# A graph network kernel: an earlier split on VectorE, and two matrix rows of the next step begun ahead of its vector

## The chip, the cores and the metric

One core of a Trainium2 chip runs the whole kernel. The metric is the device time of one execution in microseconds (us); a measurement is the median of several executions.

## What is computed

Two residual layers over a graph of 6,250 nodes with 48 features and 206,250 directed edges (cut to what matters):

```python
edge_index = jnp.stack([src, dst])
h = jnp.maximum(_layernorm(x), 0.0)
# layer 0: a gated sum over edges
gate = silu(edge_attr @ W1.T + b1) @ W2.T + b2            # edge_attr: 206250 x 40
gate = gate + jnp.sum(emb[z[src]] * (emb[z[dst]] @ adaptW.T), -1, keepdims=True)
msg = gate * h[dst] * (cw(distances) * node_mult[dst])[:, None]
agg = segment_sum(msg, src) / clip(segment_sum(node_mult[dst], src), 1e-8)
x = x + layernorm(h + agg) * gamma + beta
# layer 1: five steps of a propagation, w = dinv[row] * dinv[col]
h0 = jnp.maximum(_layernorm(x), 0.0); h = h0
for _ in range(5):
    h = 0.2 * segment_sum(w[:, None] * h[row], col) + 0.8 * h0
return x + h
```

## The kernel before

**Sizes.** The nodes are padded to 49 tiles of 128 (TILES). Edges are padded to 1,616 chunks of 128. Layer 0 handles them in 101 steps (PAIRS) of two batches of 8 chunks each; each batch is compressed to 256 kept places and each step works on 512 of them (SPAN).

**The middle stage** does two things interleaved, each engine running the same order written out by hand (`over_all`). One is the matrix of edge counts between nodes for layer 1: 25 blocks of 8 turns. In a turn VectorE makes one-hot tensors (L1101, L1103, L1106, then `c_one`), TensorE multiplies them (L952, L958), and ScalarE copies the counts to fp8 (L888, `c_took`). At the last turn of a block SP waits for all the copies, stores the block to `counts_d` (L804), and waits for the store to complete (L807) before it goes on. The other thing is the steps of layer 0. Each step i has four points k = 0 to 3, and a block holds five steps, j = 0 to 4, so 20 points on 8 turns. By POINTS, turn 0 carries k = 0, 1, 2 of j = 0; turn 1 carries (0, 3), (1, 0); turn 2 (1, 1 to 3); turn 3 (2, 0), (2, 1); turn 4 (2, 2), (2, 3), (3, 0); turn 5 (3, 1), (3, 2); turn 6 (3, 3), (4, 0), (4, 1); turn 7 (4, 2), (4, 3). An engine does its own part of a turn first, then those points. Block 0 stands alone, a loop of 9 passes holds blocks 1 to 18 two by two, block 19 follows, and the last five blocks overlap with the tiles of layer 0's end.

**A step's attributes** are fp32 numbers that TensorE takes as three bf16 parts. `raw[b]` (two buffers) gets them by DMA; SP issues it for step i + 6 at k = 3 of step i, after ScalarE has copied step i + 4 (L814, `f_raw`). The split on VectorE, in k = 0 of step i for step i + 4, is two instructions: L1116 `rest_e = raw - upper half of raw` (`f_rest`) and L1120, the third part `rest_e - upper half of rest_e`, into `parts` (`f_low`). ScalarE copies the first and second parts and some factors in k = 1 (L904 to L906, `f_fa`). VectorE's k = 1 compares places (L1124, `f_hot`). TensorE's k = 0 is the move of step i + 3 (L963 to L966, `f_move`), which reads `parts`; k = 1 holds the ranks of step i + 1 (L976 to L981, `f_rank`), the features (L971) and the gate (L1016); k = 2 the hidden layer (L1024). VectorE's k = 3 is the tail (L1134 to L1163): it waits for the ranks, then for the gate, and its results let POOL scatter the rows (L852). In this kernel there is one buffer of rests, so a split also waits until ScalarE has copied the step before.

**Layer 1** (`with_matrix` of the last block): each of 5 steps is a product of the stored count matrix with the vector `u_hl`, which holds the high and low fp16 halves side by side, in two copies that alternate. The matrix streams through a ring of 7 buffers (RING), one matrix row of 49 tiles, 0.8 MB, in each; a step is 7 rounds of 7 rows. Rows of a round go in two parts, 4 rows into PSUM bank 0 and 3 into bank 1 (PARTS = ((0, 4), (4, 3))). TensorE does 49 products for a row (L1517) and counts `d_free`, upon which SP reloads the buffer (L1426, `d_in`). ScalarE copies the low half (L1487), VectorE adds and updates (L1591 to L1601, counted in `d_dve`, five for each part), and after the last part of a step it signals `d_u`. TensorE waits for `d_u` before it begins the next step:

```python
for it in range(STEPS):
    pe.wait_ge(d_u, it + 1)
    with pe.Fori(0, ROUNDS) as r:
        ...
```

Of the kernel before, what the change touches and what calls it, by code (L numbers as in the profile page):

```python
# [8 lines left out]
P = 128  # L9
# [54 lines left out]
def gnn_kernel(nc, x, src, dst, dist, attr_r, attr_t, mult_n, types, w1t, b1, w2e, emb, emb_t, adapt_t, gamma, beta,  # L64
               edge_pairs, dst_rows, dst_heads, dst_rounds, mult_rows, out):
    ctx = ExitStack()
    with ctx:
        stage = [ctx]

        def sb(name, shape, dt=F32):  # L70
            return stage[0].enter_context(nc.sbuf_tensor(name, shape, dt))
# [448 lines left out]
        with ExitStack() as both:  # L520
# [209 lines left out]
            hot = spare[:, firsts[3]:firsts[4]].bitcast(BF).rearrange("p (n a e k) -> p n a e k", n=2, a=BATCH, k=2)  # L730
            raw = spare[:, 0:firsts[1]].rearrange("p (n c r) -> p n c r", n=2, r=R)
            raw_up = spare[:, 0:firsts[1]].bitcast(BF).rearrange("p (n c r x) -> p n c r x", n=2, r=R, x=2)[:, :, :, :, 1]
            rest_e = spare[:, firsts[1]:firsts[2]].rearrange("p (c r) -> p c r", r=R)
            rest_up = spare[:, firsts[1]:firsts[2]].bitcast(BF).rearrange("p (c r x) -> p c r x", r=R, x=2)[:, :, :, 1]
            parts = spare[:, firsts[2]:firsts[3]].bitcast(BF).rearrange("p (n c r) -> p n c r", n=2, r=WIDE)
            low_b = sb("low_b", [P, 8], BF)
            src_hot = sb("src_hot", [P, 8, P], BF)
# [15 lines left out]
            def every(q, b, n):  # L753

                return q * (n // 2) + (n // 2 if b else n)

            def inside(i, d):

                return not isinstance(i, int) or 0 <= i + d < PAIRS
# [116 lines left out]
            @block.scalar  # L876
            def _(act):
                def turn(b, slot, first, t):
                    n = b * TURNS + t
                    if t == 0 and not first:  # L880

                        act.wait_ge(c_free, b)
                    for h in range(2):
                        act.wait_ge(c_cnt, n * 2 + (h + 1))
                        act.sem_inc(s_mark, 1)
                        for i in range(2):
                            w0 = t * WPT + i * 8
                            last = nc.scalar.activation(full[:, slot, h, :, w0:w0 + 8],  # L888
                                                        counts[:, i, 0:8 * TILES].rearrange("p (w t) -> p t w", w=8),
                                                        ACT.Copy, scale=UNIT, saturate=False)  # L890
                        last.then_inc(c_took, 1)

                def point(i, b, k):
                    if k == 0 and inside(i, 0):
                        act.wait_ge(f_ej, i + 1)
                        if not (isinstance(i, int) and i < 2):
                            for s in range(2):
                                act.wait_ge(f_put[s], i * 32 - 32)
                        nc.scalar.activation(outrow[:, b, :, H:2 * H + G + 1], early[:, b], ACT.Copy).then_inc(f_late, 1)  # L899
                    if k == 1 and inside(i, 4):  # L900
                        act.wait_ge(f_rest, i + 5)
                        if not (isinstance(i, int) and i < -2):
                            act.wait_ge(f_move, i + 3)
                        nc.scalar.activation(parts[:, b, :, 0:R], raw_up[:, b], ACT.Copy)  # L904
                        nc.scalar.activation(parts[:, b, :, R:2 * R], rest_up, ACT.Copy)
                        nc.scalar.activation(parts[:, b, :, 3 * R:WIDE], facts[:, at((i + 4) * (2 * BATCH), 2 * BATCH), :], ACT.Copy).then_inc(f_fa, 1)  # L906
                    if k == 2 and inside(i, 3):
                        act.wait_ge(f_move, i + 4)
                        if not (isinstance(i, int) and i < -1):
                            act.wait_ge(f_h, i + 2)  # L910
                        nc.scalar.activation(chosen[:, 1 - b, :], bank_a[0:WIDE, :], ACT.Copy).then_inc(f_ev, 1)
                    if k == 3 and inside(i, 2):
                        act.wait_ge(f_h, i + 3)
                        if not (isinstance(i, int) and i < -1):
                            act.wait_ge(f_gate, i + 2)
                        nc.scalar.activation(hid[0:H, :], ps_h[0:H, :], ACT.Silu, bias=b1s[:]).then_inc(f_hid, 1)
                    if k == 3 and inside(i, 1):
                        act.wait_ge(f_prod, i + 2)
                        nc.scalar.activation(run16[:], ps_rank[:, :, 2, :], ACT.Copy).then_inc(f_run, 1)
                        act.wait_ge(f_m1, i + 2)  # L920
                        if not (isinstance(i, int) and i < 1):
                            act.wait_ge(f_late, i)
                        nc.scalar.activation(early[:, 1 - b, :, H:H + G], ps_feat[:, :, H:FEAT], ACT.Copy)
                        nc.scalar.activation(early[:, 1 - b, :, H + G:H + G + 1], moved[:, 1 - b, :, 2:3], ACT.Copy).then_inc(f_ej, 1)

                def tile_point(i, k):
                    if k == 0 and i + 1 < TILES:
                        act.wait_ge(g_tr, i + 2)
                        if i >= 0:
                            act.wait_ge(g_ei, i + 1)  # L930
                        for h in range(2):
                            last = nc.scalar.activation(src_hot[:, 4 * h:4 * h + 4, :], ps_src[h], ACT.Copy)
                        last.then_inc(g_trc, 1)
                    if k == 1:
                        if 1 <= i:
                            act.wait_ge(g_agg, i)
                            nc.scalar.activation(agg[:, i - 1, :], ps_agg, ACT.Copy).then_inc(g_out, 1)

                act.wait_ge(s_load, 16 * (len(loads) + 5))
                over_all(act, turn, point, tile_point)  # L940
# [133 lines left out]
            def _(dve):  # L1074
# [12 lines left out]
                def pairs(values, n, width):  # L1087
                    return values.rearrange("p (w k) -> p w k", k=2).unsqueeze(2).to_broadcast([P, n, width, 2])
# [4 lines left out]
                def turn(b, slot, first, t):  # L1093
# [13 lines left out]
                                               pairs(e_mult[k][:, bass.ds(col, WPT)], half, TILES), ALU.mult)  # L1107
                    last.then_inc(c_one, 1)

                def point(i, b, k):  # L1110
                    if k == 0 and inside(i, 4):
                        dve.wait_ge(f_raw[b], every(i + 4, b, 16))
                        if not (isinstance(i, int) and i < -3):
                            dve.wait_ge(f_fa, i + 4)
                            dve.wait_ge(f_low, i + 4)
                        V.tensor_tensor(rest_e, raw[:, b], raw_up[:, b], ALU.subtract).then_inc(f_rest, 1)  # L1116
                        if not (isinstance(i, int) and i < -2):
                            dve.wait_ge(f_move, i + 3)
                        dve.wait_ge(f_rest, i + 5)
                        V.tensor_tensor(parts[:, b, :, 2 * R:3 * R], rest_e, rest_up, ALU.subtract).then_inc(f_low, 1)  # L1120
                    if k == 1 and inside(i, 4):
                        if not (isinstance(i, int) and i < -2):
                            dve.wait_ge(f_move, i + 3)
                        V.tensor_tensor(hot[:, b], cols_b[:].unsqueeze(1).to_broadcast([P, BATCH, ROOM, 2]),  # L1124
                                        pairs(flat[:, bass.ds((i + 4) * (2 * BATCH), 2 * BATCH)], BATCH, ROOM), ALU.is_equal).then_inc(f_hot, 1)
                    if k == 3:
                        if inside(i, 1):
                            dve.wait_ge(f_rank, i + 2)
# [251 lines left out]
        with ExitStack() as st:  # L1380
# [122 lines left out]
            @block.tensor  # L1503
            def _(pe):
                def with_matrix():
                    for it in range(STEPS):
                        pe.wait_ge(d_u, it + 1)
                        with pe.Fori(0, ROUNDS) as r:
                            n = r + it * ROUNDS
                            for k, (j0, nj) in enumerate(PARTS):  # L1510
                                pe.wait_ge(d_bank[k], n + 1)
                                for j in range(j0, j0 + nj):
                                    wide = 2 * H + (1 if it == 0 else 0)
                                    pe.wait_ge(d_in[j], n * 16 + 16)
                                    pe.sem_inc(s_mark, 1)
                                    for t in range(TILES):
                                        last = nc.tensor.matmul(ps_u[k][:, j - j0, 0:wide], ring[:, j, t * P:(t + 1) * P],  # L1517
                                                                u_hl[:, it % 2, t, 0:wide], start=(t == 0), stop=(t == TILES - 1))
                                    last.then_inc(d_free, 1)

                def over_edges():
                    for p in range(L1PASSES):
# [171 lines left out]
```

## Time and profile before

| | |
|---|---|
| median of 3 runs | 2406.2 us (2404.22 to 2410.39) |
| the profiled execution's own time | 2411.98 us |
| its span, first to last instruction | 2410.1 us |
| busy: TensorE, VectorE, ScalarE, POOL | 1749.5, 1568.3, 833.0, 577.6 us |
| mean granted clock of TensorE | 0.841 |
| middle stage with the loop of steps | about 290 to 1400 us |
| layer 1, first to last product of the matrix | 1836 to 2390 us |

Busy time is the time in which instructions ran; TensorE's clock is granted as a share of full speed, 1.00 being 2.4 GHz and 0.50 being 1.2 GHz. A timeline row gives an instruction's start, its duration, its engine and line, and, in brackets, how long the engine had been idle before it and what released it.

### The profile page before, as it was taken

The page shows a single profiled execution, that of the slowest core. Times are in us where ns is not written, and L with a number is a line of the kernel's source. Part 1 is how long each engine was busy: PE and PEld are TensorE (multiplying, and loading weights), DVE is VectorE, ACT ScalarE, POOL GpSimd, SP SyncE. Part 2 cuts the span into 40 slices and gives each one's busy share as a digit, 9 for nine tenths or more (in the row PEclk, how much of TensorE's full clock was granted, in tenths as well). Part 3 has the DMA queues.
Part 4 walks back from the last instruction along what each step waited for, and adds up shares of the span by engine and source line. Part 5 has one row for each costly group of instructions (what it writes and reads, how often), then busy time and mean ns, then how long its engine had stood idle before and what let it go on. Part 6 is the DMA issues. An engine that isn't in the chain of part 4 may idle for free. (4 is left out here: it accounts for less than half of the span.)

```text
span 2410.1 us, 75586 instructions
## 1 busy us (share of the span) xinstructions
PE 1749.5 (73%) x30045; PEld 1529.7 (63%) x30045; DVE 1568.3 (65%) x3183; ACT 833.0 (35%) x1964; POOL 577.6 (24%) x519
## 2 busy tenths in 40 slices
PE   1302288787877878787878876767535999999996
PEld 1300166666666666666666665666535999999996
DVE  4634988787888878788878967878785222222223
ACT  0113165555555555555555643333321000000000
POOL 2872024343434333343334440000000000000000
PEclk9999988888888788788788965565657999999998
DMA  7991022222223222222223213332316999899996
GB/s 217 389 209 44 19 79 93 85 86 91 84 86 113 85 91 92 85 93 85 83 85 93 94 71 114 110 101 91 109 46 246 364 339 375 335 376 342 346 361 206
DMA packets 150818, 386.49 MB, mean 160 GB/s; under 512 B 63773, under 2 KB 65341, under 8 KB 150317
## 3 DMA queue, kind: packets, MB, share of 16 engines
q1 hardware_dynamic: 133716, 345.96, 41.8%
q0 software_dynamic: 16848, 36.97, 4.6%
q8 instruction: 181, 2.97, 0.5%
q14 instruction: 73, 0.60, 0.1%
HBM read 280.67 MB, written 102.19 MB: 159 GB/s over the span
## 5 line engine op out<-in xcount | busy, mean ns | idle before, releaser
L852 POOL DMA_INDIRECT by_tile<-outrow,sidx x404 | 446.7, 1106 | 786.7 <-ACT outrow L899 501.8
L1517 PE MATMUL ps_u<-u_hl,ring 128*128 128x96 f16 (+1 forms) x12005 | 540.3, 208 | 71.2 <-DVEq L1578 57.1
L1517 PEld LDWEIGHTS ps_u<-u_hl,ring 128*128 128x128 fp8e4 x12005 | 538.9, 98 | 72.6 <-issue 72.6
L888 ACT ACTIVATE full<-counts 128x392 fp8e4<-128x392 f32 x800 | 354.3, 495 | 649.1 <-PE counts L952 634.0
L952 PE MATMUL counts<-hot_tile,hot_low 64*128 64x49 f16 x6400 | 276.2, 195 | 270.9 <-DVE hot_mult L1106 229.0
L952 PEld LDWEIGHTS counts<-hot_tile,hot_low 64*128 64x128 f16 x6400 | 231.9, 102 | 363.1 <-issue 208.5
L1103 DVE TENSOR_TENSOR hot_low<-cols,e_low 128x2048 f16<-128x2048 f16 x200 | 243.8, 1219 | 0.0
L958 PE MATMUL ps_tot<-hot_mult,hot_low 128*128 128x98 f16 x3200 | 224.8, 234 | 0.0
L1591 DVE TENSOR_TENSOR t_sb<-ps_u,low_sum 128x192 f32<-128x192 f32 x70 | 23.2, 331 | 294.7 <-ACT low_sum L1487 294.7
L1106 DVE TENSOR_TENSOR hot_mult<-hot_tile,e_mult 128x784 f16<-128x784 f16 x400 | 207.4, 560 | 0.0
L1487 ACT ACTIVATE low_sum<-ps_u 128x192 f32<-128x192 f32 x70 | 21.8, 312 | 533.2 <-PE ps_u L1517 533.2
L958 PEld LDWEIGHTS ps_tot<-hot_mult,hot_low 128*128 128x128 f16 x3200 | 189.6, 112 | 10.1
L965 PEld LDWEIGHTS bank_a<-win 128*126 128x126 bf16 x1616 | 140.1, 166 | 12.1 <-issue 6.7
L965 PE MATMUL bank_a<-win 128*126 128x128 bf16 x1616 | 139.3, 251 | 0.0
L1016 PE MATMUL bank_b<-w2s,hid 49*128 49x48 f32 x808 | 126.5, 303 | 0.0
L1101 DVE TENSOR_TENSOR hot_tile<-cols,e_tile 128x784 f16<-128x784 f16 x200 | 111.9, 559 | 20.0 <-issue 19.4
L1124 DVE TENSOR_TENSOR win<-cols_b,place 128x2048 bf16<-128x2048 bf16 x101 | 123.1, 1219 | 0.0
L1016 PEld LDWEIGHTS bank_b<-w2s,hid 49*128 49x128 f32 x808 | 113.2, 214 | 7.5
L607 PE MATMUL rank<-keep,below 128*128 128x202 f16 x8 | 4.3, 535 | 128.2 <-DVE keep L649 128.2
L1024 PE MATMUL bank_d<-chosen,w1x 120*48 120x512 bf16 x303 | 95.2, 428 | 0.0
L1134 DVE CAST moved<-bank_e 128x12 f16<-128x12 f32 x101 | 16.9, 168 | 116.1 <-PE bank_e L981 116.1
L1116 DVE TENSOR_TENSOR win<-win 128x640 f32<-128x640 f32 x101 | 82.6, 818 | 9.1 <-DMA win<-in_attr_r 7.0
(287 smaller groups left out, 2541.2 us busy)
## 6 DMA issues: line engine op xcount, KB each, us to landing
ring<-counts_d SPq DMA_DIRECT2D x245, 784.0 KB, 5.9
counts_d<-full SPq DMA_DIRECT2D x50, 784.0 KB, 4.8
win<-in_attr_r SPq DMA_DIRECT2D x101, 320.0 KB, 3.1
by_tile<-zrows SPq DMA_DIRECT2D x14, 1848.0 KB, 19.4
win<-by_tile SPq DMA_DIRECT2D x98, 264.0 KB, 2.9
by_tile<-outrow,sidx POOLq DMA_INDIRECT x404
dwin<-by_dst SPq DMA_DIRECT2D x101, 60.0 KB
by_dst<-drow SPq DMA_DIRECT2D x1, 2940.0 KB, 21.0
```

Of the source, the lines that this page charges most:

```text
L852: pool.indirect_dma_start(by_tile[c // 2][:, :], bass.IndirectOffsetOnAxis(ap=sidx[:, b, c:c + 1], axis=0), outrow[:, b, c, :], None).then ...
L888: last = nc.scalar.activation(full[:, slot, h, :, w0:w0 + 8], counts[:, i, 0:8 * TILES].rearrange("p (w t) -> p t w", w=8), ACT.Copy, scal ...
L952: last = nc.tensor.matmul(counts[:, w // 8, (w % 8) * TILES:(w % 8 + 1) * TILES], hot_low[edges, t % 2, w // 2, :, w % 2], hot_tile[edges, ...
L958: nc.tensor.matmul(ps_tot, hot_low[:, t % 2, w // 2, :, w % 2], hot_mult[:, t % 2, w // 2, :, :, w % 2], start=False, stop=False)
L965: nc.tensor.matmul(bank_a[0:WIDE, BANDS[k]:BANDS[k] + ROOM], parts[:, b, k, :], here[:, k // 2, :, k % 2], start=False, stop=False)
L1016: last = nc.tensor.matmul(ps_gate[:, c, :], hid[:, c * P:(c + 1) * P], w2s[:], start=True, stop=True)
L1024: last = nc.tensor.matmul(ps_h[0:H, :], w1x[:, h, :], chosen[0:3 * R, b, :], start=(h == 0), stop=(h == 2))
L1101: V.tensor_tensor(hot_tile[:, t % 2], columns(half, TILES), pairs(e_tile[:, bass.ds(col, WPT)], half, TILES), ALU.is_equal).then_inc(c_key, 1)
L1103: V.tensor_tensor(hot_low[:, t % 2], columns(half, P), pairs(e_low[:, bass.ds(col, WPT)], half, P), ALU.is_equal)
L1106: last = V.tensor_tensor(hot_mult[:, t % 2, :, k], hot_tile[:, t % 2], pairs(e_mult[k][:, bass.ds(col, WPT)], half, TILES), ALU.mult)
L1124: V.tensor_tensor(hot[:, b], cols_b[:].unsqueeze(1).to_broadcast([P, BATCH, ROOM, 2]), pairs(flat[:, bass.ds((i + 4) * (2 * BATCH), 2 * BA ...
L1517: last = nc.tensor.matmul(ps_u[k][:, j - j0, 0:wide], ring[:, j, t * P:(t + 1) * P], u_hl[:, it % 2, t, 0:wide], start=(t == 0), stop=(t = ...
```

## The change

The split moves from k = 0 of step i (for step i + 4) to k = 2 of step i (for step i + 5), with two buffers of rests; the first one is done at the start. Its waits are written for the new place. In layer 1, from the second step on, TensorE waits for the updates of all rounds but the last, does the first 42 of 49 products of rows 0 and 4 (one in each PSUM bank), and waits for `d_u` only then. The rest of the step is in the former order.

```diff
-            rest_e = spare[:, firsts[1]:firsts[2]].rearrange("p (c r) -> p c r", r=R)
-            rest_up = ...
+            rest_all = [spare[:, firsts[1]:firsts[2]], sb("rest_1", [P, 2 * BATCH * R])[:]]
+            rest_e = [part.rearrange("p (c r) -> p c r", r=R) for part in rest_all]
+            rest_up = [...]
@@ scalar, k == 1
-                        nc.scalar.activation(parts[:, b, :, R:2 * R], rest_up, ACT.Copy)
+                        nc.scalar.activation(parts[:, b, :, R:2 * R], rest_up[b], ACT.Copy)
@@ vector
+                def split(q, x):
+                    dve.wait_ge(f_raw[x], every(q, x, 16))
+                    if not (isinstance(q, int) and q < 2):
+                        dve.wait_ge(f_fa, q - 1)
+                        dve.wait_ge(f_low, q - 1)
+                    V.tensor_tensor(rest_e[x], raw[:, x], raw_up[:, x], ALU.subtract).then_inc(f_rest, 1)
+                    if not (isinstance(q, int) and q < 2):
+                        dve.wait_ge(f_move, q - 1)
+                    dve.wait_ge(f_rest, q + 1)
+                    V.tensor_tensor(parts[:, x, :, 2 * R:3 * R], rest_e[x], rest_up[x], ALU.subtract).then_inc(f_low, 1)
+
                 def point(i, b, k):
-                    if k == 0 and inside(i, 4):
-                        dve.wait_ge(f_raw[b], every(i + 4, b, 16))
-                        if not (isinstance(i, int) and i < -3):
-                            dve.wait_ge(f_fa, i + 4)
-                            dve.wait_ge(f_low, i + 4)
-                        V.tensor_tensor(rest_e, raw[:, b], raw_up[:, b], ALU.subtract).then_inc(f_rest, 1)
-                        if not (isinstance(i, int) and i < -2):
-                            dve.wait_ge(f_move, i + 3)
-                        dve.wait_ge(f_rest, i + 5)
-                        V.tensor_tensor(parts[:, b, :, 2 * R:3 * R], rest_e, rest_up, ALU.subtract).then_inc(f_low, 1)
+                    if k == 0 and isinstance(i, int) and i == -LEAD:
+                        split(0, 0)
                     if k == 1 and inside(i, 4):
                         ...
+                    if k == 2 and inside(i, 5):
+                        split(i + 5, 1 - b)
@@ tensor, layer 1
+                    def products(it, n, j, j0, k, t0, t1):
+                        wide = 2 * H + (1 if it == 0 else 0)
+                        for t in range(t0, t1):
+                            last = nc.tensor.matmul(ps_u[k][:, j - j0, 0:wide], ring[:, j, t * P:(t + 1) * P],
+                                                    u_hl[:, it % 2, t, 0:wide], start=(t == 0), stop=(t == TILES - 1))
+                        return last
+                    def begin(it, n, k, j0):
+                        pe.wait_ge(d_bank[k], n + 1)
+                        pe.wait_ge(d_in[j0], n * 16 + 16)
+                        products(it, n, j0, j0, k, 0, TILES - RING)
+                    def row_group(it, n, k, j0, nj, begun):
+                        if not begun:
+                            pe.wait_ge(d_bank[k], n + 1)
+                        for j in range(j0, j0 + nj):
+                            first = TILES - RING if begun and j == j0 else 0
+                            if not first:
+                                pe.wait_ge(d_in[j], n * 16 + 16)
+                                pe.sem_inc(s_mark, 1)
+                            products(it, n, j, j0, k, first, TILES).then_inc(d_free, 1)
                     for it in range(STEPS):
-                        pe.wait_ge(d_u, it + 1)
-                        with pe.Fori(0, ROUNDS) as r:
-                            (the loop over parts and rows)
+                        if it == 0:
+                            pe.wait_ge(d_u, 1)
+                        else:
+                            pe.wait_ge(d_dve, (it * ROUNDS - 1) * 10)
+                            for k, (j0, nj) in enumerate(PARTS):
+                                begin(it, it * ROUNDS, k, j0)
+                            pe.wait_ge(d_u, it + 1)
+                            for k, (j0, nj) in enumerate(PARTS):
+                                row_group(it, it * ROUNDS, k, j0, nj, True)
+                        with pe.Fori(1 if it else 0, ROUNDS) as r:
+                            for k, (j0, nj) in enumerate(PARTS):
+                                row_group(it, r + it * ROUNDS, k, j0, nj, False)
```

## Rows read from the trace of the kernel before

**Rows 1.** Busy time by stretch: us, PE, PEld, DVE, ACT, POOL, PEclk, DMA share, GB/s.

```profile
1000.00:1100.00 100.00, 77.28 (x1085) 62.14 (x1085) 79.72 (x159) 53.34 (x134) 39.13 (x36) 0.83 0.29 94
...
2000.00:2050.00 50.00, 50.00 (x1147) 50.00 (x1144) 11.69 (x36) 2.20 (x7) 0.00 (x0) 1.00 0.99 376
```

**Rows 2.** Timeline of TensorE, layer 1, steps 2 to 5 (start, duration).

```profile
1949.44 106.60 PE L1517 MATMUL ps_u<-u_hl,ring 128*128 128x96 f16 x2401 [3.60 <-DVEq L1603]
2059.48 107.81 PE L1517 MATMUL ps_u<-u_hl,ring 128*128 128x96 f16 x2401 [3.44 <-DVEq L1603]
2170.71 106.81 PE L1517 MATMUL ps_u<-u_hl,ring 128*128 128x96 f16 x2401 [3.42 <-DVEq L1603]
2280.92 109.25 PE L1517 MATMUL ps_u<-u_hl,ring 128*128 128x96 f16 x2401 [3.41 <-DVEq L1603]
```

**Rows 3.** Timeline of ScalarE, copies of part 0 early in step 2.

```profile
1959.57 0.33 ACT L1487 ACTIVATE low_sum<-ps_u 128x192 f32<-128x192 f32 x1 [13.40 <-PE ps_u L1517]
...
1974.58 0.33 ACT L1487 ACTIVATE low_sum<-ps_u 128x192 f32<-128x192 f32 x1 [8.29 <-PE ps_u L1517]
```

**Rows 4.** Busy time by stretch, start of step 2.

```profile
1949.40:1951.60 2.20, 2.16 (x28) 2.19 (x29) 0.00 (x0) 0.00 (x0) 0.00 (x0) 0.50 0.53 213
```

**Rows 5.** The chain that ended last, a later round of step 5.

```profile
2314.13 15.19 PE ps_u L1517 x343
```

**Rows 6.** Waits, 1003 to 1114 us: total, times, longest.

```profile
DVE moved L1134 <- PE bank_e L981: 11.4, 5, 3.6
...
DVE early L1153 <- PE bank_b L1016: 3.7, 5, 1.6
```

**Rows 7.** Timeline of VectorE in the same pass of the loop.

```profile
1007.31 0.82 DVE L1116 TENSOR_TENSOR win<-win 128x640 f32<-128x640 f32 x1
...
1057.11 0.16 DVE L1134 CAST moved<-bank_e 128x12 f16<-128x12 f32 x1
...
1059.40 0.56 DVE L1101 TENSOR_TENSOR hot_tile<-cols,e_tile 128x784 f16<-128x784 f16 x1
...
1061.97 0.82 DVE L1116 TENSOR_TENSOR win<-win 128x640 f32<-128x640 f32 x1
...
1063.56 1.22 DVE L1124 TENSOR_TENSOR win<-cols_b,place 128x2048 bf16<-128x2048 bf16 x1
...
1071.19 0.83 DVE L1116 TENSOR_TENSOR win<-win 128x640 f32<-128x640 f32 x1 [1.38 <-DMA win<-in_attr_r]
...
1080.14 0.17 DVE L1134 CAST moved<-bank_e 128x12 f16<-128x12 f32 x1 [3.56 <-PE bank_e L981]
```

**Rows 8.** Ring loads issued from 2050 to 2056 us.

```profile
DMA to landing us min/median/max: 5.5/5.7/6.9
```

**Rows 9.** Timeline of SP's DMA issues: stores of counts, attribute loads.

```profile
1002.89 2.14 SPq L804 DMA_DIRECT2D counts_d<-full  x2
...
1011.31 0.35 SPq L814 DMA_DIRECT2D win<-in_attr_r  x1
...
1068.30 0.35 SPq L814 DMA_DIRECT2D win<-in_attr_r  x1
...
1115.50 1.43 SPq L804 DMA_DIRECT2D counts_d<-full  x2
...
1124.32 1.27 SPq L814 DMA_DIRECT2D win<-in_attr_r  x1
```

**Rows 10.** Timeline of TensorE in the same pass.

```profile
1013.74 0.63 PE L966 MATMUL bank_a<-zero_b 128*126 128x512 bf16 x1
...
1018.57 0.61 PE L952 MATMUL counts<-hot_tile,hot_low 64*128 64x49 f16 x16
...
1062.19 0.60 PE L952 MATMUL counts<-hot_tile,hot_low 64*128 64x49 f16 x16 [1.77 <-DVE hot_mult L1106]
...
1066.46 0.25 PE L981 MATMUL bank_e<-hot_place,below 128*128 128x200 f16 x1
...
1075.58 0.84 PE L952 MATMUL counts<-hot_tile,hot_low 64*128 64x49 f16 x16 [2.97 <-DVE hot_mult L1106]
```

More of the change, by code:

```diff
@@ L732, in gnn_kernel @@
             raw_up = spare[:, 0:firsts[1]].bitcast(BF).rearrange("p (n c r x) -> p n c r x", n=2, r=R, x=2)[:, :, :, :, 1]
-            rest_e = spare[:, firsts[1]:firsts[2]].rearrange("p (c r) -> p c r", r=R)
-            rest_up = spare[:, firsts[1]:firsts[2]].bitcast(BF).rearrange("p (c r x) -> p c r x", r=R, x=2)[:, :, :, 1]
+            rest_all = [spare[:, firsts[1]:firsts[2]], sb("rest_1", [P, 2 * BATCH * R])[:]]
+            rest_e = [part.rearrange("p (c r) -> p c r", r=R) for part in rest_all]
+            rest_up = [part.bitcast(BF).rearrange("p (c r x) -> p c r x", r=R, x=2)[:, :, :, 1] for part in rest_all]
             parts = spare[:, firsts[2]:firsts[3]].bitcast(BF).rearrange("p (n c r) -> p n c r", n=2, r=WIDE)
@@ L1506, in with_matrix @@
                     for it in range(STEPS):
-                        pe.wait_ge(d_u, it + 1)
-                        with pe.Fori(0, ROUNDS) as r:
-                            n = r + it * ROUNDS
+                        if it == 0:
+                            pe.wait_ge(d_u, 1)
+                        else:
+                            pe.wait_ge(d_dve, (it * ROUNDS - 1) * 10)
                             for k, (j0, nj) in enumerate(PARTS):
[L1511 to L1519, printed above, removed]
+                                begin(it, it * ROUNDS, k, j0)
+                            pe.wait_ge(d_u, it + 1)
+                            for k, (j0, nj) in enumerate(PARTS):
+                                row_group(it, it * ROUNDS, k, j0, nj, True)
```

## The prediction, made before the change was run

> **What bounds the kernel now.** I read the stretches first, then the timelines. Two stages matter. In the middle stage (layer 0's edges, some 290 to 1400 us) no engine is full: VectorE is busy 80 of 100 us, TensorE 77, at a granted clock between its two levels [rows 1]. They take turns at waiting. In layer 1 (1836 to 2390 us) TensorE is busy without a break [rows 1] except at the four changes of the step [rows 2].
>
> Layer 1: a round of 7 matrix rows takes 15.01 us (two starts of ScalarE's copy of part 0, 1959.57 and 1974.58 [rows 3]), so a row of 49 products takes 2.14. At each change TensorE idles for 3.60, 3.44, 3.42 and 3.41 us, 13.9 in all, while VectorE finishes the last part. Then the clock stands at half, 1.2 GHz [rows 4]. The four steps last 430.5 us [rows 2] where 4 x 7 x 15.01 = 420.3 is the undisturbed time: 10.2 lost. In step 5 the six later rounds take 15.19 each [rows 5], 1.1 us that has nothing to do with the start, so 9.1 is the price of the low clock.
>
> Middle stage: the loop body is two blocks. In the pass at 1003 to 1114 us VectorE waits for TensorE 11.4 us ahead of the tails (for the ranks) and 3.7 in them (for the gate) [rows 6], and 1.4 for a load of attributes [rows 7]: 16.5 in all, about half in each block. Its pieces, by start to start in [rows 7]: a turn (L1101 to L1106) 2.6; the split 1.6; the place comparison (L1124) 1.1 (1.22 busy, less the overlap with its successor that the rows show). Its tail of a step (k = 3), 2.3 to 2.4, lies between the starts 1057.11 and 1059.40. A block holds 8 turns and 5 of each of the others.
>
> **The change in layer 1.** It moves 2 x 42 products of the next step ahead of the wait for d_u. They read columns that rounds 0 to 5 finished. Their cost is 84 x 2.14/49 = 3.67 us, a little more than the gap of 3.4 to 3.6, so d_u has come when they are done. Bank 0 is free at once. Bank 1 is freed by VectorE's first add, 0.7 us or so into the gap, before row 4 wants it at +1.84. Nothing is added to TensorE's work. The new wait is d_in of slot 4, which used to be asked for four rows later. That slot is freed two rows (4.3 us) before the step ends, and a ring load lands 5.7 us after its issue, 6.9 at most there [rows 8]: there at +1.4 to +2.6, against +1.84. So 0 to 0.8 us of waiting per change; I take 0.4. TensorE waits only 0.4 us, so I expect the clock to stay up, as it does in step 1 without a pause. Gain: 13.9 + 9.1 - 4 x 0.4 = 21.4 us. If the clock fell anyway it would be 12.3; with no slot wait, 23.0.
>
> The rule that speaks against this: a stretch of 50 us moves 376 GB/s [rows 1], and TensorE's pace of 0.803 MB per 2.14 us asks for 375. The Trainium skill's page "DMA: Bandwidth & Descriptors", section "Where 436 GB/s comes from", puts the limit of loads from HBM at some 358 GB/s for a core; by that the closed gaps would only turn into waits for the ring. The trace stands above that figure for 50 us on end, so the rule gets a small chance.
>
> **The change in the middle stage.** Each split (L1116, L1120) has the same two instructions, and no DMA is added or moved on SP's or POOL's queue. Only its place on VectorE changes: split(q) leaves k = 0 of step q - 4 for k = 2 of step q - 5. In a block of 8 turns the splits were at turns 0, 1, 3, 4, 6 and are now at 0, 2, 4, 5, 7. What was hoped for is plain: at turns 2 and 4 it now stands ahead of the tail, where VectorE waits for the ranks, and the turns after the tail (2, 5) and turn 4 come 1.6 us earlier relative to what precedes them. Two waits come along.
>
> First, f_move >= q - 1: the second half of the split now waits for the move of step i + 3, which TensorE does in the same step's k = 0. At turn 4 in the pass shown I replay it to about 1.3 us, ending 0.8 us ahead of the ranks, which VectorE would await there anyhow: it costs nothing of itself, and the hoped-for filling of that wait is gone. Ahead of the tails at turns 2 and 7 the move has long been done.
>
> Second, f_raw at turn 0. The attributes of that split are loaded by SP at the previous block's last point (k = 3), behind the store of the counts, for whose completion SP waits. In the pass shown the last turn of a block ends on VectorE at 1057.1 (call it T), the load is issued at 1068.30 (T + 11.2) [rows 9], and it lands at T + 14.1, where L1116 starts after 1.4 us of waiting [rows 7]. In the order of before, VectorE comes to it after the tail, turn 0, split, comparison, turn 1 and a tail: T + 12.7. In the new order it comes after split, tail, turn 0 and comparison: T + 1.6 + 2.4 + 2.6 + 1.1 = T + 7.7. It stands 6.4 us. Behind it in VectorE's queue are turn 1, and so TensorE's turn 1, and the tail of the block's first step.
>
> What that leaves, second block of a pass. TensorE now idles 3.6 us ahead of turn 0 (VectorE's split comes between its turn 7 and turn 0), where it was 1.77, and drops to the low clock there instead of before turn 2 as now (2.97 us idle; both in [rows 10]). The stall hides behind a slow turn 0, move and ranks. Then turn 1 ends at T + 14.1 + 1.6 + 2.6 = T + 18.3, tail and turn 2 follow at T + 23.3. In the kernel before, turn 2 ends at T + 18.3 already (TensorE takes it up at 1075.58 [rows 10]), but then VectorE waits until 1080.14 [rows 7] for slow ranks. In the new order the ranks at full clock come 3.3 us after turn 2 (from TensorE's turn 0 at 1062.19 to the last rank product's end at 1066.71 [rows 10], less 1.4 for the move that turn 2 doesn't have, plus 0.2 for the signal): T + 26.6 against T + 23.0 now. The second gap (1.6 for the gate) vanishes, and the splits behind that tail are done already. Waits of the block: 6.4 for the load, 0.3 and 1.3 ahead of the tails, 0.3 twice for the gate, 8.6 against 8.2 now: +0.4. If TensorE instead drops ahead of turn 1, the ranks are 1.4 later: +1.9. I take +0.8.
>
> First block (after the loop's jump): turn 0 ends at 1007.31, the comparison at 1008.4; the load was issued at 1011.31 [rows 9] and lands 2.9 later, at 14.2, as the move ends, 1014.37 [rows 10]. Split to 1016.0, turn 1 to 1018.6. TensorE was free for turn 1 at 1018.57 [rows 10]: level. With the later waits shortened in one place (2.2 to 0.6) I get 8.7 against 8.3 now, and up to +1.3 where the load follows the store by 8.8 us instead of 8.4 (1115.50 to 1124.32, [rows 9]). I take +1.0.
>
> Blocks 1 to 18 are nine passes, block 19 follows: 9 x (1.0 + 0.8) + 1.0 = +17.2 us. Bounds: every old wait for the ranks absorbed, the stalls alone remaining, gives -2.7 a pass, -24 in all; the low clock met at its worst gives 1.3 + 1.9 a pass and some following of it, +33.
>
> After a pause of 3.6 us the rows show the clock at 0.50 [rows 4]. What the stall does to the clock is the mechanism of the +33. The Trainium skill's "TensorE: Matmul & The Clock Gate", section "HAM oscillation — how this bites in real kernels", describes it: each burst begins at the low clock because of the wait ahead of it; by that the longer stall would cost every block.
>
> **The sum.** The profiled execution took 2411.98 us, 1.9 of it outside the span of 2410.1; the median of the three runs is 2406.2, 0.24% less. I apply the difference to the median: 2406.2 + 17.2 - 21.4 = 2402.0 us.
>
> **Rivals.** (1) The waits in the middle stage are absorbed: splits fill the rank waits and the stall at turn 0 only replaces them; the stage is level within 5 us, and the time is 2406.2 - 21.4 = 2385. For it: VectorE's amount of work is unchanged and it has 16.5 us of waits a pass to trade. Against: the ranks follow the stalled turn. Chance 0.26. (2) The other side: the f_raw stall costs its bound. TensorE starts turn 1 at the low clock and the turns behind it follow: +33 - 21.4 = 2418. It decides from 0.8 + 1.0 growing beyond 3.2 us a pass. Chance 0.20. (3) Layer 1 gives less: the clock drops all the same (12.3, 2411), or the ring binds: at the mean that its 245 loads of 0.803 MB make over the 554 us of the stage now, 355 GB/s, nothing would be gained (2423); at the 376 of the stretch read nothing is lost. Chance 0.16 for both. By the page's 358 GB/s the loads would take 549 us, an estimate, and the gain would be some 5. (4) That the change does nothing: its layer 1 part can't, unless slot 4 lands after +3.7; 0.02, held in (3). My own forecast: 0.38.
>
> **Numbers.** The likeliest is 2402, its own range 2395 to 2410. The range runs from a little below rival 1 to rival 2: 2382 to 2418. Some 0.3%, 7.2 us, is what a measurement of this kernel can tell from no change. Faster by more: all of rival 1 and a third of mine, 0.39. Slower by more: most of rival 2 and a part of rival 3, 0.23. Between: 0.38.
>
> **What would show it.** Layer 1: TensorE's idle time at the four changes falls from 3.4 to 3.6 to under 1 us, the windows after them show full clock, the steps take 105 to 106 us, and the stage is some 21 us shorter. Any wait of L1517's rows is for the ring. Middle stage: L1116 waits for the attribute load in nearly every block, 5 to 6 us, some 100 us in all where single microseconds were; L1134's wait for ranks shrinks from the 11.4 us a pass to 5 or so; L1120 waits for the move about a microsecond at turn 4; the time from one jump to the next, 112.6 by two stores (1002.89 and 1115.50, [rows 9]), grows by 1 to 3. I am wrong if the load lands earlier relative to turn 0 than I replayed, or if TensorE's clock through a pass differs from today's by more than the one drop I moved.

## The result, and the profile after

The changed kernel is slower: 2426.7 us (median of 7 runs, 2418.1 to 2433.3) against 2408.6 for the kernel before (also 7 runs), a ratio of 1.0081 (95% interval 1.0060 to 1.0101). One of the seven runs of the kernel before, at 2935.7 us, was a slow one and is left out of the ratio. The forecast was 2402, between 2382 and 2418. Its profiled execution took 2431.2 us with a span of 2429.5, 19.4 more than before.

The span splits in two. TensorE's first product of layer 1 starts 38.0 us later than before (1873.75 against 1835.76), and layer 1 from there to its last product takes 535.9 us instead of 554.4. So what lies ahead of layer 1 costs 38.0 and layer 1 gives 18.5. The 38.0 lie in the loop of steps: its nine passes, from the store of block 0 to the store of block 18, take 1046.8 us (328.77 to 1375.55) where they took 1008.8 (331.57 to 1340.41).

**Layer 1.** Timeline of TensorE after the change (start, duration, idle time before), to be held against [rows 2]:

```profile
1873.75 242.41 PE L1515 MATMUL ps_u<-u_hl,ring 128*128 128x97 f16 x5403 [57.08 <-DVEq L1605]
2116.45 97.35 PE L1515 MATMUL ps_u<-u_hl,ring 128*128 128x96 f16 x2220 [0.28 <-issue]
2214.79 5.70 PE L1515 MATMUL ps_u<-u_hl,ring 128*128 128x96 f16 x126 [1.00 <-issue]
2221.29 5.71 PE L1515 MATMUL ps_u<-u_hl,ring 128*128 128x96 f16 x127 [0.80 <-issue]
2227.28 77.81 PE L1515 MATMUL ps_u<-u_hl,ring 128*128 128x96 f16 x1770 [0.28 <-issue]
2305.45 19.82 PE L1515 MATMUL ps_u<-u_hl,ring 128*128 128x96 f16 x449 [0.36 <-DMA ring<-counts_d]
2325.48 5.73 PE L1515 MATMUL ps_u<-u_hl,ring 128*128 128x96 f16 x127 [0.21 <-issue]
2331.48 78.22 PE L1515 MATMUL ps_u<-u_hl,ring 128*128 128x96 f16 x1783 [0.27 <-issue]
```

The four gaps of 3.4 to 3.6 us are gone: the first row runs through the end of step 1, all of step 2 and a piece of step 3. New short pauses stand elsewhere, 3.2 us in all, and only one has a releaser: 0.36 us for a ring load. It comes after 9646 products, which is four steps of 2401 and 42 more, so it is the wait for slot 4 at the last change of a step. The busy time by stretch at the first change of a step, against [rows 4], where the clock was 0.50:

```profile
1983.00:1986.00 3.00, 3.00 (x71) 2.98 (x69) 0.86 (x4) 0.29 (x1) 0.00 (x0) 1.00 0.96 376
1986.00:1990.00 4.00, 4.00 (x94) 4.00 (x92) 1.06 (x4) 0.00 (x0) 0.00 (x0) 1.00 0.92 318
...
2000.00:2050.00 50.00, 49.98 (x1143) 49.87 (x1140) 13.26 (x42) 1.87 (x6) 0.00 (x0) 1.00 0.99 382
```

Full clock all the way, and 382 GB/s from memory over 50 us.

**Middle stage.** Waits of VectorE from 300 to 1460 us (total, times, longest):

```profile
DVE rest L1116 <- DMA win<-in_attr_r: 70.3, 10, 7.9
DVE win L1116 <- DMA win<-in_attr_r: 62.9, 10, 7.6
DVE moved L1140 <- PE bank_e L982: 33.7, 23, 3.1
DVE win L1120 <- PE bank_a L967: 28.3, 21, 1.6
DVE early L1159 <- PE bank_b L1017: 23.3, 41, 1.6
```

And of the kernel before, in the same stretch:

```profile
DVE moved L1134 <- PE bank_e L981: 116.1, 55, 3.6
DVE early L1153 <- PE bank_b L1016: 44.5, 56, 1.9
DVE win L1116 <- DMA win<-in_attr_r: 7.0, 6, 1.5
```

What was hoped for has happened: the waits for ranks and gate fell from 161 to 57 us. What the move brought in is larger: 133 us for the attribute load, 20 times, and 28 for the move of the same step. Over the nine passes alone VectorE's waits, the jumps of the loop among them, grew from 173.5 to 217.5 us: the load from 7.0 to 125.1, the move from nothing to 26.8, ranks and gate together from 146.9 down to 46.7. The rest of its time in them is 6 us shorter, which makes the 38. One pass of the loop, the longer of VectorE's waits in it, against [rows 7]:

```profile
1037.74 0.82 DVE L1116 TENSOR_TENSOR win<-win 128x640 f32<-128x640 f32 x1 [5.41 <-DMA win<-in_attr_r]
1038.77 0.83 DVE L1120 TENSOR_TENSOR win<-win 128x640 bf16<-128x640 f32 x1 [0.21 <-PE bank_a L967]
...
1050.96 0.17 DVE L1140 CAST moved<-bank_e 128x12 f16<-128x12 f32 x1 [1.18 <-PE bank_e L982]
...
1053.64 0.36 DVE L1159 TENSOR_TENSOR early<-bank_b,cut_k 128x192 f32<-128x192 f32 x1 [1.61 <-PE bank_b L1017]
...
1063.46 0.83 DVE L1120 TENSOR_TENSOR win<-win 128x640 bf16<-128x640 f32 x1 [1.42 <-PE bank_a L967]
...
1096.30 0.83 DVE L1116 TENSOR_TENSOR rest<-win 128x640 f32<-128x640 f32 x1 [7.89 <-DMA win<-in_attr_r]
...
1109.83 0.17 DVE L1140 CAST moved<-bank_e 128x12 f16<-128x12 f32 x1 [1.66 <-PE bank_e L982]
...
1121.30 0.83 DVE L1120 TENSOR_TENSOR win<-rest 128x640 bf16<-128x640 f32 x1 [1.61 <-PE bank_a L967]
```

The order of events around the longer stall, from the timeline of all engines (against [rows 9, 10]); the stall's end, 1096.30, lies between the last two rows:

```profile
1080.75 0.82 DVE L1116 TENSOR_TENSOR win<-win 128x640 f32<-128x640 f32 x1
...
1082.26 0.59 PE L953 MATMUL counts<-hot_tile,hot_low 64*128 64x49 f16 x16
...
1085.74 0.89 SPq L805 DMA_DIRECT2D counts_d<-full  x2
...
1093.00 0.35 SPq L815 DMA_DIRECT2D win<-in_attr_r  x1
...
1100.69 0.84 PE L953 MATMUL counts<-hot_tile,hot_low 64*128 64x49 f16 x16 [4.26 <-DVE hot_mult L1107]
```

VectorE ended turn 7 at 1080.75, but TensorE took it up only at 1082.26, since it was still busy with turn 6's points. The block's store follows TensorE, the load follows the store, and turn 1 follows the load. The same place in the kernel before:

```profile
1057.40 0.59 PE L952 MATMUL counts<-hot_tile,hot_low 64*128 64x49 f16 x16
...
1060.89 0.89 SPq L804 DMA_DIRECT2D counts_d<-full  x2
```

In both kernels the store stands 3.5 us behind TensorE's start of turn 7. The load follows the store by 7.3 us (7.4 before), and L1116 starts 3.3 us behind the load's issue (2.9 before). From store to store the pass takes 116.3 us (1027.32 to 1143.60) where it took 112.6.

### The profile page after: what moved, and what is told of

It is laid out like the page before. It is cut to its first block and busy times, and to the rows that moved or that the text cites. A ratio compares the mean times of both kernels' runs of the same rounds, so it can differ in the third digit from the quotient of the medians.

```text
span 2429.5 us, 75569 instructions
## 1 busy us (share of the span) xinstructions
PE 1755.9 (72%) x30045; PEld 1537.6 (63%) x30045; DVE 1563.8 (64%) x3183; ACT 833.4 (34%) x1964; POOL 606.6 (25%) x519
## 5 line engine op out<-in xcount | busy, mean ns | idle before, releaser
L853 POOL DMA_INDIRECT by_tile<-outrow,sidx x404 | 476.1, 1178 | 800.3 <-ACT outrow L900 534.7
L953 PE MATMUL counts<-hot_tile,hot_low 64*128 64x49 f16 x6400 | 285.4, 198 | 299.8 <-DVE hot_mult L1107 267.1
L953 PEld LDWEIGHTS counts<-hot_tile,hot_low 64*128 64x128 f16 x6400 | 240.8, 104 | 388.8 <-issue 235.0
L959 PE MATMUL ps_tot<-hot_mult,hot_low 128*128 128x98 f16 x3200 | 233.9, 240 | 0.0
L959 PEld LDWEIGHTS ps_tot<-hot_mult,hot_low 128*128 128x128 f16 x3200 | 198.0, 116 | 10.6
L966 PEld LDWEIGHTS bank_a<-win 128*126 128x126 bf16 x1616 | 155.6, 182 | 14.3 <-issue 10.6
L966 PE MATMUL bank_a<-win 128*126 128x128 bf16 x1616 | 153.9, 267 | 0.0
L1102 DVE TENSOR_TENSOR hot_tile<-cols,e_tile 128x784 f16<-128x784 f16 x200 | 112.0, 560 | 19.4 <-issue 18.9
L1017 PE MATMUL bank_b<-w2s,hid 49*128 49x48 f32 x808 | 115.9, 286 | 0.0
L1017 PEld LDWEIGHTS bank_b<-w2s,hid 49*128 49x128 f32 x808 | 103.1, 197 | 6.8
L1116 DVE TENSOR_TENSOR rest<-win 128x640 f32<-128x640 f32 x50 | 41.0, 820 | 70.3 <-DMA win<-in_attr_r 70.3
```

Of the source, the lines that this page charges most:

```text
L853: pool.indirect_dma_start(by_tile[c // 2][:, :], bass.IndirectOffsetOnAxis(ap=sidx[:, b, c:c + 1], axis=0), outrow[:, b, c, :], None).then ...
L953: last = nc.tensor.matmul(counts[:, w // 8, (w % 8) * TILES:(w % 8 + 1) * TILES], hot_low[edges, t % 2, w // 2, :, w % 2], hot_tile[edges, ...
L959: nc.tensor.matmul(ps_tot, hot_low[:, t % 2, w // 2, :, w % 2], hot_mult[:, t % 2, w // 2, :, :, w % 2], start=False, stop=False)
L966: nc.tensor.matmul(bank_a[0:WIDE, BANDS[k]:BANDS[k] + ROOM], parts[:, b, k, :], here[:, k // 2, :, k % 2], start=False, stop=False)
L1017: last = nc.tensor.matmul(ps_gate[:, c, :], hid[:, c * P:(c + 1) * P], w2s[:], start=True, stop=True)
L1102: V.tensor_tensor(hot_tile[:, t % 2], columns(half, TILES), pairs(e_tile[:, bass.ds(col, WPT)], half, TILES), ALU.is_equal).then_inc(c_key, 1)
```

## The experiments

Twelve kernels, each with five rounds against the kernel before, whose median in these rounds lay between 2405.3 and 2408.4.

**One part at a time.** The moved split without the early rows, and the early rows without the moved split.

```diff
 # e1: the change, with layer 1's product loop as before
-  begin(...) / row_group(...)
+  pe.wait_ge(d_u, it + 1); with pe.Fori(0, ROUNDS) as r: ...
 # e2: the kernel before, with begin / row_group
```

> The kernel before with the moved split and its two buffers alone; layer 1 as it was. Theory A (the loss is the wait for the attribute load at turn 0, and the two parts add): the middle stage is 38 us longer, as in the changed kernel, so the time is some 2444 to 2448 against 2408, with about 130 us of waiting at L1116. Rival B (the parts do not add: the larger part of the loss comes with layer 1's longer code or from somewhere else in the program): at most 2430.

> The kernel before with the rows opened early in layer 1 alone. Theory A: the middle stage is untouched and layer 1 is 18.5 us shorter, as it is in the changed kernel: some 2389. Rival: the full 23 us of gaps and low clock come back when the rest of the program is as before, 2385; or by rival B nothing is gained, 2405 and more.

Measured: 2440.8 us for the split alone (ratio 1.0144, 1.0120 to 1.0168), 2394.8 for the rows alone (0.9941, 0.9919 to 0.9962). The parts work against each other with the signs of theory A and nearly add: +33.2 - 12.8 = +20.4, measured +18.1. Each is some 5 us smaller than the profiles had it. The middle stages of single executions differ more than that: in two profiles with the middle stage of before (e2, e10) layer 1 starts at 1835.28 and 1827.74, and in e1's, with the moved split, at 1863.84 and not at 1873.75. So 38.0 is the difference of one pair, and 33.2 is the better figure for the moved split. The same goes for the short pauses of layer 1 (5 us of them in e2's profile, 3 in the changed kernel's). Rival B falls.

**The load ahead of the store.** SP issues a step's attributes at k = 1, so the last load of a block goes out at turn 6 and not behind the block's store at turn 7; once in the changed kernel (e3), once in the kernel before (e4), and once there with the early rows (e5).

```diff
-                    if k == 3 and inside(i, 6) and (not isinstance(i, int) or i + 6 > 1):
+                    if k == 1 and inside(i, 6) and (not isinstance(i, int) or i + 6 > 1):
                         sp.wait_ge(f_fa, i + 5)
```

> The changed kernel, with SP issuing the attribute load at k = 1 of the step instead of k = 3, so that the last one of a block (turn 6) goes out ahead of the block's store. Theory A: the waits at L1116 fall from 133 us to under 10, the middle stage loses its 38 us, and since the splits then fill the waits for the ranks it becomes shorter than before by 10 to 25 us: 2365 to 2385. Rival C (the second half's new wait for the move, and turns at the low clock, are what costs): the wait at L1116 goes, but L1120 waits that much longer, and the time stays within 10 us of 2427.

> The kernel before, with the attribute load issued at k = 1. Theory A: only the 7 us of waiting at L1116 can be had, so 0 to 8 us shorter, 2400 to 2408. Rival D (the earlier load is worth much by itself, whatever the place of the split): 2395 or less.

> The kernel before with its split where it was, the attribute load issued at k = 1, and the rows opened early in layer 1. If the moved split is worth nothing once the load is early, this is as fast as the changed kernel with the early load (2372): 2390 - 13 to 18 = 2372 to 2377. If the moved split is worth what was hoped for (1.6 us in most steps), this is 10 us or more behind it: 2382 and more.

Measured: e3 2372.5 us (0.9858, 0.9833 to 0.9883), e4 2390.4 (0.9937, 0.9913 to 0.9960), e5 2374.8 (0.9853, 0.9832 to 0.9875). With one word changed the changed kernel gains 54 us. So the loss hangs on the load's late issue. But rival C had a part of the truth; e3's waits, 300 to 1400 us:

```profile
DVE win L1120 <- PE bank_a L967: 114.5, 41, 5.6
DVE moved L1140 <- PE bank_e L982: 24.4, 27, 3.2
...
DVE rest L1116 <- DMA win<-in_attr_r: 0.5, 1, 0.5
```

The wait went from L1116 to L1120: at turn 0 the second half of the split now waits for the move, 4.1 and 5.5 us in the pass read. Something still stands ahead of turn 1, only shorter: over the nine passes VectorE's waits are 165.4 us, 52 fewer than in the changed kernel, and the loop is 54 shorter (992.4). And e4 contradicts my expectation: in the old order the early load is worth 17 us, not the 7 of its visible wait. Theory A priced that wait alone. In e4 the waits for the ranks and the gate fell too, 116.1 to 103.3 and 44.5 to 34.2. A short wait on VectorE may come back as later ones, through TensorE's next turn; this is an argument and not shown, as in e5's profile, with the same middle stage, the two fell less (from 300 to 1400 us to 110.5 and 36.8, from 112.8 and 40.2). e5 and e3 differ by 2 us: the moved split, in the place it was given, is worth nothing even when its load is there.

**Another place for the split.** At the head of k = 3, behind turn 1 and directly ahead of the tail; with the early load (e6) and with the late one (e8).

```diff
-                    if k == 2 and inside(i, 5):
+                    if k == 3 and inside(i, 5):
                         split(i + 5, 1 - b)
```

> The changed kernel with the early load, and the split at the head of k = 3 (turns 1, 2, 4, 6, 7 of a block) instead of in k = 2 (turns 0, 2, 4, 5, 7). The wait for the move at turn 0 (114 us at L1120 in the run with the early load) then has turn 1 ahead of it. Theory A': the wait falls below 40 us, turn 1 is signalled some 5 us earlier, and the split still fills the wait for the ranks: 2345 to 2365. Rival: the move's wait is the ranks' wait in another name, nothing is won: 2368 to 2378.

> The changed kernel with the load where it was (k = 3) and the split at the head of k = 3. The stall at L1116 then begins one turn (2.6 us) later and stands in front of nothing but the tail: 5 us where it was 7.5, some 85 to 95 us in all instead of 133, and TensorE has turn 1 in time. If the damage comes from turn 1 standing behind the stall: 2390 to 2405. If the stall's length alone counts: 2410 to 2420.

Measured: e6 2331.9 us (0.9681, 0.9661 to 0.9700), e8 2379.2 (0.9878, 0.9855 to 0.9901). Both are better than I had expected. e8's waits:

```profile
DVE rest L1116 <- DMA win<-in_attr_r: 46.5, 10, 5.5
DVE win L1116 <- DMA win<-in_attr_r: 40.1, 10, 5.2
DVE moved L1140 <- PE bank_e L982: 29.5, 21, 3.0
DVE win L1120 <- PE bank_a L967: 22.5, 20, 1.6
DVE early L1159 <- PE bank_b L1017: 22.3, 40, 1.6
```

86.6 us of waiting for the load remain, and yet the kernel is 28.6 us faster than before and 47 faster than the changed one. I had meant e8 to tell the length of the stalls from their place, but it does not. VectorE comes to the load one turn later, so the stalls are 46.6 us shorter than the changed kernel's 133.2, as much as the whole gain of 47. From the length alone I should have expected 2427 less 47, 2380, and not 2410 to 2420. Nor did turn 1 behind the stall lengthen what came after: in the same stretch the changed kernel waits 47.5 us for the ranks and the gate (27.0 and 20.5), and e8, which has turn 1 ahead of the stall, 51.8. What remains in e8 stands in place of the 153.0 us that the kernel before waits for them. In e6 the wait at L1120 is 58.5 us where e3 had 114.5.

One account holds for all these orders. Over the nine passes e8 takes 997.1 us with 169.1 of VectorE's waits, and e6 950.7 with 120.8. Without the waits every version with the moved split has 827 to 830 us left, and every one with the old split 834 to 835. What an order is worth is what it takes off VectorE's waits as a whole.

**Is it TensorE's clock?** In the pass read the changed kernel has turn 1 at the low clock only in the even block (0.84 us for its 16 products, against 0.60 at 1042.33 in the odd one). Small products of zeros on TensorE, into unused columns of the bank of `ps_tot`, keep it busy while it waits: ahead of turns 0 and 1 of even blocks in the changed kernel (e7, e9), ahead of turn 3 in e6 (then e11) and in the kernel before (e12).

```diff
                     n = b * TURNS + t
+                    if slot == 0 and not first and t < 2:          # e7: 20, 40; e9: 20, 75
+                        for _ in range((20, 40)[t]):               # e11, e12: t == 3, 45
+                            nc.tensor.matmul(ps_tot_bank[0:WIDE, 384:512], zero_b[:, 0:WIDE], ..., start=False, stop=False)
                     pe.wait_ge(c_one, n + 1)
```

> The changed kernel, with 20 and 40 small products of zeros on TensorE ahead of its waits for turns 0 and 1 of every even block, so that it is not idle while VectorE waits for the attributes. The stall itself stays (7 to 8 us at L1116). If the low clock after the pause is a part of the loss (I put it at 1 to 2 us in each of 9 or 10 such blocks), the granted clock in those turns is full and the time 10 to 20 us shorter: 2407 to 2417. If the loss is the stall alone: 2424 to 2430, or longer where the products delay a turn.

> The changed kernel with 20 and 75 small products of zeros ahead of turns 0 and 1 of every even block; 20 and 40 left 1.95 us of idleness before turn 1 and it still ran at the low clock. Now the products reach to the signal of turn 1. If the low clock after the stall is a part of the loss, turn 1 and what follows run at full clock and the time is 5 to 15 us shorter than the changed kernel's 2427. If the stall alone is the loss: 2422 to 2432.

Measured: e7 2427.2 us (1.0082, 1.0064 to 1.0099), e9 2432.3 (1.0121, 1.0098 to 1.0143). e9's TensorE at the stall:

```profile
1090.53 4.54 PE L949 MATMUL ps_tot<-zero_b 128*126 128x128 bf16 x75
1097.14 0.59 PE L956 MATMUL counts<-hot_tile,hot_low 64*128 64x49 f16 x16 [2.07 <-DVE hot_mult L1110]
```

The 16 products of turn 1 take 0.59 us here and took 0.84 in the changed kernel (1100.69 above): this turn has the full clock. VectorE still waited 7.87 us for the load. Behind turn 1 it waited 0.56 us for the ranks where it had waited 1.66, but the time of the whole did not fall. e7 had left turn 1 at the low clock (0.81), so it alone would have told nothing. The low clock at these turns is not where the loss lies, so my rival 2 falls with its mechanism. What the zeros cost by themselves is not known, so a gain of about 1 us a block may be hidden in that.

> The kernel with the early load and the split at the head of k = 3 (2332), with 45 small products of zeros on TensorE ahead of turn 3 of every block but the first, where it idles 3.4 us and then runs at 1.2 GHz. If the low clock there is on the path of the ranks: the waits of 1.2 us for the move and 1.2 for the ranks vanish, 10 to 25 us shorter, 2307 to 2322. If VectorE is the bound whatever TensorE's clock: 2328 to 2336.

> The kernel before with only the 45 small products of zeros ahead of turn 3 of every block but the first. In the kernel with the early load and the late split they were worth 30 us (2332 to 2302). If the low clock at turn 3 is on the path of the ranks whatever the order of VectorE's work: 20 to 30 us here too, 2378 to 2388. If the other waits of the order of before (the splits between a tail and its next turn) hide it: less than 10 us, 2397 or more.

Measured: e11 2302.2 us (0.9569, 0.9543 to 0.9595), e12 2364.8 (0.9827, 0.9804 to 0.9849). Ahead of turn 3, after the tail of j = 1, TensorE idles 3.4 us in each block of the pass read in e6, and in the kernel before 3.38 in the odd block and 2.74 in the even one. There the same products are worth 30 us in e6's order and 44 in the old one, more than I had expected. The turn in e6, from the timeline:

```profile
1091.12 0.84 PE L953 MATMUL counts<-hot_tile,hot_low 64*128 64x49 f16 x16 [3.39 <-DVE hot_mult L1107]
...
1096.57 0.83 DVE L1120 TENSOR_TENSOR win<-win 128x640 bf16<-128x640 f32 x1 [1.15 <-PE bank_a L967]
```

The same turn in e11, with the products of zeros (L949) ahead of it:

```profile
1073.22 2.81 PE L949 MATMUL ps_tot<-zero_b 128*126 128x128 bf16 x45
1076.68 0.60 PE L956 MATMUL counts<-hot_tile,hot_low 64*128 64x49 f16 x16 [0.65 <-DVE hot_mult L1110]
...
1081.02 0.82 DVE L1123 TENSOR_TENSOR win<-win 128x640 bf16<-128x640 f32 x1
...
1082.49 0.59 PE L956 MATMUL counts<-hot_tile,hot_low 64*128 64x49 f16 x16
```

In e6 VectorE's L1120 waits for a slow move; in this block of e11 it does not. e11, with early load, late split, early rows and zeros ahead of turn 3, is the fastest version: 4.3% below the kernel before.

**The clock in layer 1 by itself.** The early products are done and thrown away.

```diff
                     for it in range(STEPS):
+                        if it:
+                            (the 84 early products, with their own start and stop; the rows begin again below)
                         pe.wait_ge(d_u, it + 1)
```

> The kernel before; in layer 1 the 84 early products are done at each change of the step, but thrown away: the rows then begin again at their first product after the wait for d_u. The gap is filled and nothing is saved of the work. If my two terms of layer 1 are right (gap 13.9, low clock 9.1), this keeps the second alone: the steps take 105 to 106 us of useful work, 9 us less in all, 2398. If the clock term is not real: 2407 or more.

Timeline of TensorE in layer 1 of e10: the products thrown away (L1513), and the steps (L1525).

```profile
2048.02 3.82 PE L1513 MATMUL ps_u<-u_hl,ring 128*128 128x96 f16 x84
2051.67 105.28 PE L1525 MATMUL ps_u<-u_hl,ring 128*128 128x96 f16 x2401
2156.79 3.87 PE L1513 MATMUL ps_u<-u_hl,ring 128*128 128x96 f16 x84
2160.50 105.25 PE L1525 MATMUL ps_u<-u_hl,ring 128*128 128x96 f16 x2401
```

Three of the four steps take 105.25 to 105.28 us when TensorE has not been idle, and the other 105.4 beside a pause of 0.79, against 106.6 to 109.3 in [rows 2]. The four are 9.2 us shorter together. Of this 1.1 belongs to the later rounds of step 5 ([rows 5]), so the clock's part is 8.1 where I had put 9.1. Two pauses and fillers longer than the gaps take 2 us back in this profile. The median, 2403.5 (0.9988, 0.9975 to 1.0000), shows only 2 us, less than this measurement can tell from nothing. The clock term is seen in the steps' lengths; the whole kernel's time does not confirm it.

## Why the prediction was wrong

**What held.** Layer 1's mechanism: gaps closed, clock kept, 84 products instead of them. The gain is 18.5 us in the profile where I had 21.4, and 13 to 16 by the medians (e2 against before, the changed kernel against e1, e5 against e4). The profile's 18.5 are 13.9 for the gaps and 7.8 for the clock (I had 9.1), less 3.2 of new pauses where I had allowed 1.6 for the slot. The slot wait came at one change of four, with 0.36 us. The other pauses appear in the second round of a step, often after every 126 or 127 products, 0.2 to 1.1 us each. What releases them was not tried and stays open. Beyond that one wait the ring did not bind: 382 GB/s over 50 us. By the 358 GB/s of the Trainium skill's "DMA: Bandwidth & Descriptors", section "Where 436 GB/s comes from", it would have. The page has this figure as half of what two cores share; here one core ran alone and the measurement stands above it, and the measurement decides.

Named rightly were also the two new waits of the split, the place of each, and their order of size: L1116 at turn 0 in every block, L1120 about 1.4 us at turn 4.

**The step that failed** is "What that leaves", the sum of VectorE's waits in a pass, with its counterpart for the first block. I had them at 8.6 and 8.7 us, 17.3 for a pass against 16.5 now, and took +1.8. In the pass read they are 11.9 and 10.1, 22.0 together, against those 16.5; that pass grew by 3.7 and the nine by 38.0, and by the medians the moved split costs 33.2 (e1), where I had 17.2. The saving on ranks and gate came, 100 us over the nine passes, but 118 for the load and 27 for the move outweigh it. Three things were wrong in the working.

First, the stall itself: "It stands 6.4 us" was 7.9. I had let the store keep its distance of 3.8 us from VectorE's last turn. But the store keeps its distance from TensorE, 3.5 us in both kernels. In the kernel before TensorE took the turn up 0.3 us after VectorE's end (1057.40 against 1057.11). With the turn signalled earlier relative to TensorE's work, TensorE was 1.5 us behind (1082.26 against 1080.75), so the store came 5.0 us after VectorE's end and the load with it. That is 1.2 of the 1.5 us; most of the rest is the landing, 3.3 us after the issue instead of 2.9. An event that I moved forward on one engine stayed where it was on the next.

Second, the waits behind it. In the second block I had 0.3 for the ranks and they cost 1.7; in the first I had 0.6 for the ranks, and ranks and gate cost 1.2 and 1.6.

Third, the bound of the loss. I put +33 on the low clock at turns 0 and 1 and gave that rival 0.20. That e1 costs 33.2 is luck of the number: e9 has the full clock there and no gain. The loss is the wait for the load, less what it replaces. This is shown from two sides: with the load ahead of the store (e3) the wait for it is gone, the wait for the move has grown in its place, VectorE's waits are 52 us fewer in all, and the kernel gains 54; with the load as late and the split one turn later (e8) the waits for it are 46.6 us shorter and the kernel 47. Why the rest of VectorE's time is 6 us shorter with the moved split, and what makes the early load worth 17 us in the old order, stays open.

The direction: a forecast of 2402 with 0.39 for faster rested on two terms of opposite sign and nearly equal size. The one with four places and simple cover was off by 3 us in the profile and 6 to 9 by the medians, the other, of 19 blocks, by 21 and 16.

**The gate of the clock.** The Trainium skill's "TensorE: Matmul & The Clock Gate", section "HAM oscillation — how this bites in real kernels", has each burst begin at the low clock because of the wait ahead of it. The runs agree with that for turn 3 (30 and 44 us), and show no gain for turns 0 and 1 of the changed kernel's even blocks. I had it priced at the place where it hardly matters and not at the place where it does.

## What to carry to other kernels

When work is moved to an earlier place in an in-order engine, look first at what its input's transfer is queued behind, on the issuing queue; a load that sits behind "store and wait for it" is late by the whole store, whichever step it serves. Then count the new wait whole, against the waits that it replaces: here 145 us of new waits stood against 100 saved, and one turn later the wait for the same late load was 47 us shorter, and so was the kernel. And an event made earlier on one engine moves its followers only where they were waiting for it. Last, an experiment that is to tell two causes apart needs the forecast of each worked out to the end: in e8 the length of the stalls gives 2380 and their place the 2390 to 2405 that I expected, too near each other for the measured 2379 to choose a cause by.

## What the runs showed of the hardware

TensorE's clock can cost much in a stage in which TensorE itself is busy only 77 of 100 us: 45 products of zeros a block (2.8 us of useless work, in 24 blocks) made the old kernel 44 us faster. Behind a pause of 2.7 to 3.4 us the 16 products of turn 3 take 0.84 us and with the zeros ahead 0.60, and VectorE's waits over the nine passes fall from 173.5 to 136.3 us (e12). It depends on the place: ahead of turns 0 and 1 of the changed kernel's even blocks such products gained nothing (e9). A second finding: 7 us of visible waiting for a load (L1116, before) were worth 17 us when removed (e4), for a reason that is not shown.
